# The last stretch of a fused attention and mixture-of-experts kernel: another division of the elementwise work between ScalarE, VectorE and GpSimd

**Profile.** How to read it: one execution, slowest core, us unless ns; L and a number is a source line. 1 busy time by engine, 2 the same in 40 slices (tenths; PEclk the granted TensorE clock), 3 DMA queues, 4 the chain that set the end, 5 groups by cost and what they waited for, 6 DMA issues and landing times.

```text
span 1269.0 us, 35994 instructions
## 1 busy us (share of the span) xinstructions
PE 1107.4 (87%) x14740; PEld 826.4 (65%) x14740; DVE 1039.2 (82%) x2437; ACT 885.2 (70%) x1584; POOL 1002.0 (79%) x799
## 2 busy tenths in 40 slices
PE   4878987799999999999999999999999999723881
PEld 2767876266767677676676777767777677613770
DVE  5587764889898988989989898898989986763875
ACT  3646663398888888888888888888888899311320
POOL 3665776399989989999999998988989899362654
PEclk9889997799999999999999999999999999755995
DMA  6193002321321213122221222221212110015883
GB/s 228 36 192 89 2 2 74 90 56 51 79 57 55 58 48 79 40 71 51 56 76 43 55 55 68 65 54 55 57 51 52 38 29 2 14 38 156 249 262 147
DMA packets 50177, 94.55 MB, mean 75 GB/s; under 512 B 8928, under 2 KB 19168, under 8 KB 49760
## 3 DMA queue, kind: packets, MB, share of 16 engines
q1 hardware_dynamic: 46128, 81.21, 23.1%
q0 software_dynamic: 3888, 11.08, 3.7%
HBM read 43.96 MB, written 16.71 MB: 48 GB/s over the span
## 4 chain that ended last, share of the span: by engine, by line
PE 55%; DVE 20%; POOL 8%; ACT 7%; issue 4%; SPq 4%; DMA 2%; DVEq 0%; POOLq 0%; ACTq 0%
PE psS L1281 7%; PE psS L1280 7%; PE psS L1302 4%; PE psS L1303 4%; PE psO L1194 4%; PE psO L1206 4%; PE psS L1304 4%; PE psT L1206 3%; POOL probs L744 3%; PE psT L1229 3%; ACT probs L953 2%; PE psT L1223 2%; ACT arena L965 2%; SPq L558 2%; POOL probs L672 2%
## 5 line engine op out<-in xcount | busy, mean ns | idle before, releaser
L744 POOL TENSOR_TENSOR probs<-arena,probs 128x512 f16<-128x512 f32 x576 | 654.8, 1161 | 72.4 <-ACT probs L953 70.1
L965 ACT ACTIVATE arena<-psS 128x512 f32<-128x512 f32 x576 | 338.2, 587 | 94.1 <-PE psS L1281 56.0
L953 ACT ACTIVATE probs<-arena 128x512 f16<-128x512 f32 x576 | 361.1, 627 | 13.8
L1302 PE MATMUL psS<-vb,probs 128*128 128x65 f16 x2304 | 302.3, 192 | 8.1 <-DVE arena L1757 3.6
L1303 PE MATMUL psS<-vb,probs 128*128 128x64 f16 x2304 | 303.6, 194 | 0.0
L1304 PE MATMUL psS<-vb,probs 128*128 128x65 f16 x2304 | 301.8, 192 | 0.0
L1302 PEld LDWEIGHTS psS<-vb,probs 128*128 128x128 f16 x2304 | 220.2, 97 | 72.2 <-issue 19.7
L1303 PEld LDWEIGHTS psS<-vb,probs 128*128 128x128 f16 x2304 | 215.4, 97 | 59.4
L1280 PE MATMUL psS<-arena 128*128 128x512 f16 (+3 forms) x768 | 250.0, 326 | 0.6 <-ACT arena L965 0.3
L1281 PE MATMUL psS<-arena 65*128 65x512 f16 (+3 forms) x768 | 245.8, 328 | 0.0
L1304 PEld LDWEIGHTS psS<-vb,probs 128*128 128x128 f16 x2304 | 216.7, 98 | 0.0
(11 more groups left out here) (289 smaller groups left out, 2737.4 us busy)
## 6 DMA issues: line engine op xcount, KB each, us to landing
arena<-arena SPq DMA_DIRECT2D x240, 128.0 KB, 2.4
arena<-w_exp_dram SPq DMA_DIRECT2D x40, 384.0 KB, 4.3
arena<-xnT_d SPq DMA_DIRECT2D x16, 512.0 KB, 3.7
wkv<-w_d SPq DMA_DIRECT2D x16, 352.0 KB, 4.3
rows_in<-arena POOLq DMA_DIRECT2D x2, 2580.0 KB, 30.9
arena<-rows_in SPq DMA_DIRECT2D x40, 64.5 KB, 3.7
arena<-x_dram SPq DMA_DIRECT2D x4, 512.0 KB, 5.2
hres<-x_dram SPq DMA_DIRECT2D x4, 512.0 KB, 5.3
```

The costliest lines, as they stand in the source:

```text
L744: pool.tensor_tensor(pl[:, r, :], pf[:, r, :], ph[:, r, :], ALU.subtract).then_inc(lo_P, 1)
L953: act.activation(ph[:, s % RING, :], pf[:, s % RING, :], ACT.Copy).then_inc(b_hi, 1)
L965: act.activation(pf[:, s % RING, :], score_banks[s % SCORES], ACT.Exp).then_inc(b_exp, 1)
L1302: pe.matmul(dst, high, vb[:, p, j, 0:OW], start=first, stop=False, skip_group_check=True)
```

**Starting point.**

| what | us |
|---|---|
| median of three runs (lowest, highest) | 1268.01 (1265.45, 1268.71) |
| the profiled execution's own time | 1270.83 |
| span of its trace | 1269.0 |
| busy: PE / VectorE / ScalarE / GpSimd | 1107.4 / 1039.2 / 885.2 / 1002.0 |
| the four reads of `rows_out` are issued from | 1247.16 |
| last VectorE instruction starts | 1264.77 |

**Reference program.**

```python
# x: (4, 1024, 128) float32; mod from _silu(c) @ wmod, six rows of 128 for each batch
gb = (2 * (gb >= 0) - 1) * jnp.maximum(jnp.abs(gb), 0.25)
h = _layernorm(x, axis=-1) * (1 + ca) + sa
x = x + ga * attention_1(h)                      # single-head attention
h = _layernorm(x, axis=-1) * (1 + cb) + sb
x = x + gb * ffn(h)                              # causal attention, then _moe:
# _moe: out[token] = sum over k of scores[token, k] * (y[token] if the choice fits, else xf[token])
#   y[token] = gelu(xf @ w2e * (xf @ w1e)) @ w3e of the token's expert
```

**Patch.** For batches 1 to 3 ScalarE multiplies the gathered rows by `wy`, eight instructions for each batch, as soon as that batch's read has landed; VectorE then multiplies the whole batch by the broadcast row of `gb` and adds `hres`, one instruction each. For batch 0 VectorE keeps its eight combined instructions and adds `hres` itself. GpSimd's two additions and their semaphore go.

```diff
 # SyncE
             for b in range(B):
-                if b < 2:
-                    sp.wait_ge(fin_P, b + 1)
-                else:
-                    sp.wait_ge(fin, b - 1)
+                sp.wait_ge(fin, b + 1)
                 sp.dma_start(out[b].rearrange("(p j) e -> p j e", p=P), yg[b]).then_inc(out_done, 16)
 # GpSimd
-            for b in range(2):
-                pool.wait_ge(weighted, b + 1)
-                pool.tensor_tensor(yg[b], yg[b], hres[:, b, :, :], ALU.add).then_inc(fin_P, 1)
 # ScalarE
+            for b in range(1, B):
+                act.wait_ge(gath[b], 16)
+                for j in range(NT):
+                    ins = act.activation(yg[b][:, j, :], yg[b][:, j, :], ACT.Copy, scale=wy[:, b, j:j + 1])
+                ins.then_inc(weighted, 1)
 # VectorE
             for b in range(B):
-                v.wait_ge(gath[b], 16)
-                for j in range(NT):
-                    ins = v.scalar_tensor_tensor(yg[b][:, j, :], yg[b][:, j, :], wy[:, b, j:j + 1], mod[:, b, 3 * D:4 * D],
-                                                 ALU.mult, ALU.mult)
-                if b < 2:
-                    ins.then_inc(weighted, 1)
+                if b == 0:
+                    v.wait_ge(gath[b], 16)
+                    for j in range(NT):
+                        ins = v.scalar_tensor_tensor(yg[b][:, j, :], yg[b][:, j, :], wy[:, b, j:j + 1],
+                                                     mod[:, b, 3 * D:4 * D], ALU.mult, ALU.mult)
                 else:
-                    vch(ins)
-                    v.tensor_tensor(yg[b], yg[b], hres[:, b, :, :], ALU.add).then_inc(fin, 1)
+                    v.wait_ge(weighted, b)
+                    ins = v.tensor_tensor(yg[b], yg[b], bc_mod(b, 5), ALU.mult)
+                vch(ins)
+                v.tensor_tensor(yg[b], yg[b], hres[:, b, :, :], ALU.add).then_inc(fin, 1)
```

More of the change, by code:

```diff
@@ L407, in build @@
         scat = sem("scat")
-        weighted, fin_P = sem("weighted"), sem("fin_pool")
+        weighted = sem("weighted")
         weights_in = [sem(f"weights_in{k}") for k in range(SLOTS)]
```

**Outcome.** About level: a run takes 0.23% less time than it did.

| | before | after |
|---|---|---|
| median of 14 runs (lowest, highest), us | 1266.62 (1263.32, 1268.86) | 1264.04 (1260.73, 1265.91) |
| ratio after / before, 95% interval | | 0.9977 [0.9968, 0.9987] |
| the profiled execution's own time, us | 1270.83 | 1262.57 |
| span of its trace, us | 1269.0 | 1260.3 |
| first weighting to the end of the last addition, us ("the stretch") | 1250.89 to 1265.99: 15.10 | 1246.23 to 1257.27: 11.04 |

The kernel is faster by 0.23%, 2.9 us with an interval of 1.6 to 4.1. The stretch that the change rewrites is 4.06 us shorter.

What follows compares the result with a forecast made beforehand. VectorE was taken to set the end: 2.13 + 7 x 1.22 = 10.7 us of work, plus waits of 0.4 and 0.1 or so, ending near 1262.3 instead of 1266.0; 3.6 us off 1268.0 gives 1264.4 us, between 1261.8 and 1267.2.

Steps and rivals of the forecast that it cites:

- GpSimd holds VectorE up by about 2.0 us on each of two instructions: Kernel before: beside GpSimd's additions, one VectorE addition took 3.24 us against 1.22, and eight weightings 4.19 against 2.13.
- ScalarE keeps up, about 2.5 us for a batch against VectorE's 2.44: Batches 1 to 3: ScalarE's eight weightings, starting 0.30 us apart, almost exactly match VectorE's gating and addition.
- the estimate of 1.3 us between the landings of the first two batches: Batch 1 lands some 1.3 us after batch 0, so ScalarE has it weighted at 1254.7 us.
- the forecast wait of 0.4 us for the first: VectorE, free at 1254.3 us, waits about 0.4 us for ScalarE's batch 1, ready at 1254.7.
- The further waits of 0.1 us for each batch: After batch 1, VectorE waits 0.1 us or so for ScalarE on each later batch.
- about 11.4: Changed stretch: VectorE, starting when the first read lands at 1250.89 us, ends near 1262.3 instead of 1266.0.
- 10.7: VectorE's own work after the change: 2.13 us of weighting plus seven additions and gatings of 1.22 us each.
- All two-operand instructions slow down beside ScalarE: Slower side, chance 0.04: all seven gatings and additions take 3.24 us, VectorE is busy 24.8 us, kernel takes 1277.7.
- 3.6 us off the whole kernel: VectorE's earlier end, with the last write following as before, takes 3.6 us off 1268.0, at the edge of 0.3%.
- a change within 0.3%: Whole kernel: chance 0.56 for within 0.3%, against 0.40 for faster by more and 0.04 for slower.
- 1264.4: Predicted time of the whole changed kernel in us, between 1261.8 and 1267.2.

**Why the prediction was right.**

The main cause of the measured outcome: VectorE no longer meets additions of GpSimd's, which had cost it 4.08 us where doing them itself costs 2.44, and ScalarE has taken over 24 of its 32 weightings. The stretch from VectorE's first weighting to its last addition fell from 15.10 to 11.04 us, and the kernel by 2.9 us (1.6 to 4.1).

**"GpSimd holds VectorE up by about 2.0 us on each of two instructions": shown.** With GpSimd's two additions left out, and VectorE's instructions as before, the stretch took 11.02 us, 4.08 less, and the addition of 3.24 us took 1.22. Put back into the changed kernel, they lengthened two of its gatings from 1.22 to 1.92 and 3.09 us, and the stretch from 11.04 to 12.86. A gating or addition that is held ends about 1.1 us after GpSimd's addition, so it does nearly all of its work, 1.22 us when alone, behind it: the two run one after the other. The Trainium skill gives a reason, in the page "SBUF — State Buffer", section "Who interferes with whom": a VectorE instruction with two inputs in SBUF and a GpSimd instruction that reads SBUF contend for a shared read port, and that contention is an exclusive lock. The traces agree in that the two took turns, with these 1.1 us; the port itself no run shows.

**The share of each half, which the prediction did not separate.** With VectorE doing all four additions itself and ScalarE not helping, the stretch took 13.51 us: taking GpSimd out is worth 1.59 us, because two additions cost VectorE 2.44 us of its own work and free it of 4.08 us of blocking. The other 2.47 us of the stretch (13.51 to 11.04) come from ScalarE: in each of three batches one gating replaces eight weightings on VectorE, 3.54 us in its chain instead of 6.33, less one wait of 0.33 us. The shares depend on the order. With ScalarE's help first, and GpSimd still adding two batches, the stretch fell by 2.24 us; taking GpSimd out as well gave the other 1.82.

**"ScalarE keeps up, about 2.5 us for a batch against VectorE's 2.44": right, but for the later waits.** It took 7.13 us for three batches. ScalarE started 1.30 us after VectorE's first weighting, as the estimate of 1.3 us between the landings of the first two batches had it, and the forecast wait of 0.4 us for the first was 0.33. The further waits of 0.1 us for each batch did not come, and there the forecast missed: ScalarE stayed just ahead, and a gating starts while the addition before it still finishes, so that gating and addition take 2.40 us together. This is why the stretch is 11.04 us where the forecast had about 11.4 (its own terms, 10.7, 0.4 and twice 0.1, add up to 11.3).

**"All two-operand instructions slow down beside ScalarE" (the slower side): refuted.** All seven additions and gatings took 1.22 to 1.23 us, four of them wholly beside ScalarE's weightings and a fifth for most of its length.

**The size.** Forecast were 3.6 us off the whole kernel, and a change within 0.3% was given the largest chance, 0.56; the stretch gave 4.06 us, the kernel 2.9, or 0.23%. The forecast and the stretch both lie inside the interval of 1.6 to 4.1 us. The nearness of 1264.4 to the measured 1264.04 us owes something to chance: the forecast counted from a median of three runs, 1268.01, and fourteen gave 1266.62.

**What stays open.** Whole-kernel times scatter by more than the effect, and do not follow the stretch closely:

| kernel | stretch, against 15.10 us | whole kernel, from the ratio's interval, us |
|---|---|---|
| the change | -4.06 | -2.9 (-4.1 to -1.6) |
| VectorE adds all four, ScalarE not used | -1.59 | -2.0 (-3.6 to -0.5) |
| GpSimd's additions left out | -4.08 | -6.0 (-7.9 to -4.2) |
| the change with GpSimd's additions put back | -2.24 | -1.0 (-2.7 to +0.6) |

The differences between the two columns go both ways, up to 1.9 us. For the kernel without GpSimd's additions, the largest, a part goes with the mean granted TensorE clock of whole executions. Of the 23 runs of the kernel before that were taken with the experiments, that with the highest (0.949 of full speed) took 1263.82 us, and the two with the lowest (0.938 and 0.940) 1270.50 and 1272.82; a straight line through all 23 falls by 0.66 us for each 0.001. The five runs without GpSimd's additions had 0.946 on average against 0.944, which is worth some 1.3 us by that line, an estimate from these runs; that the clock is the cause was not tried. The profiled executions say where such differences can arise. ScalarE's cast of the attention probabilities marks the start of the main loop; its first and last start (in us) before and after are these:

```profile
L953 ACT ACTIVATE probs<-arena x576: 612/630/647, 245.6 to 1081.6; 128x512 f16<-128x512 f32 x192
```

```profile
L947 ACT ACTIVATE probs<-arena x576: 612/630/654, 240.4 to 1075.9; 128x512 f16<-128x512 f32 x192
```

The executions are already 5.2 us apart there, in code that the change does not touch, and nearly 1000 us ahead of it. From there to the issue of the four reads they need almost the same time, 1001.6 and 1002.0 us. So of the 8.7 us between the two profiled spans, only 4.06 belong to the change. In the profiled executions of the three other kernels this cast starts at 242.0 to 242.5 us, and the profiled execution of the kernel before, 1270.83 us, took longer than each of its 14 runs above (1268.86 at most): most of the early difference is on its side. Whether the first 246 us differ from kernel to kernel or only from run to run was not tried.

**What to carry to other kernels.**

Work handed from VectorE to GpSimd may not be off VectorE's path when both engines read pairs of inputs from SBUF at the same time: in the kernel before, each GpSimd addition of 128 x 1024 cost VectorE about 2.04 us, where doing it itself costs 1.22. Look for instructions of one shape with two durations, and for what ends just before the long ones end; no wait on a semaphore shows this blocking. Here ScalarE could take work over without slowing VectorE: additions and gatings beside its weightings kept their 1.22 to 1.23 us.

**What the runs showed of the hardware that was not expected.**

- The blocking went both ways. With GpSimd's additions put back into the changed kernel, each took 2.34 us; VectorE was idle at their starts. In the kernel before, its first addition was recorded over some 6.3 us, from 1253.16, and ended 2.2 us after the last of the weightings that VectorE went on issuing behind one another, at an unchanged pace (24 in 6.40 us before, in 6.39 us without GpSimd).
- So VectorE was not held by an addition of GpSimd's that was waiting. It was held only once its row of weightings ended (its addition waits for the last of them), and again when it went from that addition to the next batch's weightings. Why GpSimd got its turn at these two places and not between two weightings was not tried.
